# A one-core audio tower: tokens numbered clip by clip across the partitions, and the state's decay moved from GpSimd to VectorE

### What does this kernel compute?

```python
blocks = x.reshape(64, 47, 16, 256)                          # after padding
w = softmax(blocks @ w_proj_w + w_proj_b, over the 16 rows)
wmean = sum(w * blocks); wvar = sum(w * (blocks - wmean) ** 2); bmax = blocks.max(rows)
h = layernorm(concat(wmean, sqrt(wvar), bmax) @ s_proj_w + s_proj_b) + pos_emb
q, k, v = projections of layernorm(h)
state = decay * state + (1 - decay) * softmax_over_heads(q . k) * v     # token after token in a clip
h = h + layernorm((q * state + sigmoid(q * aug_param)) @ Wo + bo)
h = h + shared_ffn(layernorm(h)) ; the routed experts' sum is added to the first 8 tokens
```

### What does the change do?

Tokens are now numbered clip-major: partition 2c holds the even block of clip c and partition 2c+1 the odd one, so that a tile's rows of a clip lie on neighbouring partitions. The transfers lose the outer dimension of two: token rows are one transfer with 64 outermost rows, block rows four of 16 clips each, position rows and stores one transfer where there were two. The views of the state, the first tokens' columns, the padding tile and the count of routed tokens follow the new order. The product of the even state with the decay goes from GpSimd to VectorE, at the start of the period.

```diff
-    token = (p[:, None, None] % CLIPS) * NBLK + 2 * t + p[:, None, None] // CLIPS
+    token = (p[:, None, None] // 2) * NBLK + 2 * t + p[:, None, None] % 2
...
             def load_token_rows(tile):
                 t, p, n = tile
                 done(sp, "maxed8", tile, 2)
-                sp.dma_start(xt[p][:], x[:, bass.ds(2 * t * BLOCK, 2 * BLOCK), :].rearrange("b (tl r) d -> tl b (r d)", tl=2)).then_inc(xt_in[p], 16)
+                sp.dma_start(xt[p][:], x[:, bass.ds(2 * t * BLOCK, 2 * BLOCK), :].rearrange("b r d -> b (r d)")).then_inc(xt_in[p], 16)
 
             def load_first_rows():
                 for part in range(Q):
                     cols = slice(part * JR * D, (part + 1) * JR * D)
-                    sp.dma_start(xt[0][:, cols], x[:, 0:2 * BLOCK, :].rearrange("b (tl r) d -> tl b (r d)", tl=2)[:, :, cols]
+                    sp.dma_start(xt[0][:, cols], x[:, 0:2 * BLOCK, :].rearrange("b (tl r) d -> b tl (r d)", tl=2)[:, :, cols]
                                  ).then_inc(first_in[part] if part < Q - 1 else xt_in[0], 16)
 
             def load_block_rows(tile):
                 t, p, n = tile
                 done(sp, "summed", tile, 2)
                 for s in range(ST):
-                    tl, bh = s // 2, s % 2
-                    src = x[bh * BL:(bh + 1) * BL, bass.ds((2 * t + tl) * BLOCK, BLOCK), :]
+                    src = x[s * BL // 2:(s + 1) * BL // 2, bass.ds(2 * t * BLOCK, 2 * BLOCK), :]
                     sp.dma_start(xx[p][:, 0, s * JR * D:(s + 1) * JR * D],
-                                 src.rearrange("b (q j) d -> b q (j d)", q=Q)).then_inc(xx_in[p], 16)
+                                 src.rearrange("b (q j) d -> b q (j d)", j=JR)).then_inc(xx_in[p], 16)
 
             def load_last_token_rows(tile):
 
...
             def load_pos(tile):
                 t, p, n = tile
                 done(sp, "posb", tile, 2)
-                for tl in range(2):
-                    sp.dma_start(pos[p][tl * CLIPS:(tl + 1) * CLIPS, :],
-                                 a["L0_tok_pos_emb"][bass.ds(2 * t + tl, 1), :].broadcast_to([CLIPS, D])).then_inc(pos_in[p], 16)
-
-            def store(tile, steps=2):
+                both = a["L0_tok_pos_emb"][bass.ds(2 * t, 2), :].rearrange("(a t) d -> a (t d)", a=1)
+                sp.dma_start(pos[p][:], both.broadcast_to([CLIPS, 2 * D])).then_inc(pos_in[p], 16)
+
+            def store(tile):
                 t, p, n = tile
                 done(sp, "h3ed", tile)
-                for tl in range(steps):
-                    sp.dma_start(out[:, bass.ds(2 * t + tl, 1), :].rearrange("b t d -> b (t d)"),
-                                 h3[p][tl * CLIPS:(tl + 1) * CLIPS, :]).then_inc(stored[p], 16)
+                sp.dma_start(out[:, bass.ds(2 * t, 2), :].rearrange("b t d -> b (t d)"), h3[p][:]).then_inc(stored[p], 16)
+
+            def store_last(tile):
+                t, p, n = tile
+                done(sp, "h3ed", tile)
+                sp.dma_start(out[:, 2 * t:NBLK, :].rearrange("b t d -> b (t d)"), h3[p][0:P:2, :]).then_inc(stored[p], 16)
...
 
                 done(pool, "stated1", tile, 1)
                 done(pool, "stated0", tile, 1)
-                pool.tensor_tensor(carried[:], state[1 - tile[1]][:, :, CLIPS:P], decay[:], ALU.mult).then_inc(S["carriedd"], 1)
+                pool.tensor_tensor(carried[:], state[1 - tile[1]][:, :, 1:P:2], decay[:], ALU.mult).then_inc(S["carriedd"], 1)
 
             def spread_weights(tile):
 
...
                 done(pool, "h2ed", tile, 1)
                 pool.tensor_tensor(h1b[:], h1[tile[1]][:], att_b, ALU.add).then_inc(S["h1bed"], 1)
 
-            def decay_state(tile):
-                done(pool, "stated0", tile)
-                pool.tensor_tensor(decayed[:], state[tile[1]][:, :, 0:CLIPS], decay[:], ALU.mult).then_inc(S["decayedd"], 1)
-
             def period(at, k):
                 if at(5):
-                    decay_state(at(5))
                     residual_bias(at(5))
                 if at(4):
                     carry_state(at(4))
...
                 now, u_now = state[tile[1]], qvu[:, :].rearrange("p (c n) -> p c n", c=NC)
                 done(dve, "uTed", tile)
                 done(dve, "carriedd", tile)
-                dve.tensor_tensor(now[:, :, 0:CLIPS], carried[:], u_now[:, :, 0:CLIPS], ALU.add).then_inc(S["stated0"], 1)
+                dve.tensor_tensor(now[:, :, 0:P:2], carried[:], u_now[:, :, 0:P:2], ALU.add).then_inc(S["stated0"], 1)
+
+            def decay_state(tile):
+                done(dve, "stated0", tile)
+                dve.tensor_tensor(decayed[:], state[tile[1]][:, :, 0:P:2], decay[:], ALU.mult).then_inc(S["decayedd"], 1)
 
             def odd_state(tile):
                 now, u_now = state[tile[1]], qvu[:, :].rearrange("p (c n) -> p c n", c=NC)
                 done(dve, "decayedd", tile)
-                dve.tensor_tensor(now[:, :, CLIPS:P], decayed[:], u_now[:, :, CLIPS:P], ALU.add).then_inc(S["stated1"], 1)
+                dve.tensor_tensor(now[:, :, 1:P:2], decayed[:], u_now[:, :, 1:P:2], ALU.add).then_inc(S["stated1"], 1)
 
             def query_state(tile):
                 done(dve, "stated1", tile)
...
                 t, p, n = tile
                 done(dve, "downed", tile)
                 if not (isinstance(n, int) and n < 1):
-                    dve.wait_ge(stored[p], 32 * n)
+                    dve.wait_ge(stored[p], 16 * n)
                 dve.tensor_tensor(h3[p][:], bank[7][:, 0:D], h2[p][:], ALU.add).then_inc(S["h3ed"], 1)
 
             def period(at, k):
+                if at(5):
+                    decay_state(at(5))
                 if at(1):
                     dots(at(1), 0)
                 if at(5):
```

More of the change, by code:

```diff
@@ L55 @@
 C_SEL = C_LT4 + G * G
-C_END = C_SEL + PAIRS
+C_EVEN = C_SEL + PAIRS
+C_END = C_EVEN + 1
 MATS = [(6, D), (2, CH), (2, CH), (2, CH), (NC, D), (2, E + D), (2, D), (2, D), (NC,), (NC,)]
@@ L82, in constants @@
     c[:, C_SEL:C_SEL + PAIRS] = p[:, None] % PAIRS == np.arange(PAIRS)[None, :]
+    c[:, C_EVEN] = p % 2 == 0
     return c
@@ L272, in block_ready @@
             if is_tile(tile, TILES - 1):
-                eng.wait_ge(last_xx_in, 16 * 11)
+                eng.wait_ge(last_xx_in, 16 * 9)
             else:
@@ L326, in load_last_token_rows @@
                 done(sp, "maxed8", tile, 2)
-                sp.dma_start(xt[p][0:CLIPS, 0:valid], x[:, start:ROWS, :].rearrange("b r d -> b (r d)")).then_inc(last_xt_in, 16)
-                sp.dma_start(xt[p][0:CLIPS, valid:], zeros[:, valid:]).then_inc(last_xt_in, 16)
-                sp.dma_start(xt[p][CLIPS:P, :], zeros[:, :]).then_inc(last_xt_in, 16)
+                sp.dma_start(xt[p][0:P:2, 0:valid], x[:, start:ROWS, :].rearrange("b r d -> b (r d)")).then_inc(last_xt_in, 16)
+                sp.dma_start(xt[p][0:P:2, valid:], zeros[:, valid:]).then_inc(last_xt_in, 16)
+                sp.dma_start(xt[p][1:P:2, :], zeros[:, :]).then_inc(last_xt_in, 16)
             def load_last_block_rows(tile):
@@ L337, in load_last_block_rows @@
                 done(sp, "summed", tile, 2)
[L338 to L347, removed]
+                by_group = lambda rows_of: x[:, rows_of, :].rearrange("(s c) j d -> c s (j d)", s=ST)
+                cols = xx[p][:, 0, :].rearrange("p (s n) -> p s n", s=ST)
+                for q in range(Q - 1):
+                    sp.dma_start(cols[q:P:2 * Q, :, :], by_group(slice(start + q * JR, start + (q + 1) * JR))).then_inc(last_xx_in, 16)
+                sp.dma_start(cols[Q - 1:P:2 * Q, :, 0:left], by_group(slice(start + full, ROWS))).then_inc(last_xx_in, 16)
+                sp.dma_start(cols[Q - 1:P:2 * Q, :, left:], zeros[0:P // (2 * Q), 0:ST * (JR * D - left)]).then_inc(last_xx_in, 16)
+                for q in range(Q, 2 * Q):
+                    sp.dma_start(cols[q:P:2 * Q, :, :], zeros[0:P // (2 * Q), :]).then_inc(last_xx_in, 16)
             def load_pos(tile):
@@ L372, in window_of_loads @@
                 if at(6):
-                    store(at(6), 1 if is_tile(at(6), TILES - 1) else 2)
+                    store_last(at(6)) if is_tile(at(6), TILES - 1) else store(at(6))
                 if at(0):
@@ L409, in _ @@
                     for p in range(2):
-                        sp.wait_ge(stored[p], 32 * 2)
+                        sp.wait_ge(stored[p], 16 * 2)
                     sp.dma_start(first8[:], out[0, 0:E, :]).then_inc(first8_in, 16)
@@ L420, in _ @@
                 window_of_loads(window(k), k)
-            sp.wait_ge(stored[0], 32 * (TILES // 2))
-            sp.wait_ge(stored[1], 32 * (TILES // 2) - 16)
+            for p in range(2):
+                sp.wait_ge(stored[p], 16 * (TILES // 2))
             sp.wait_ge(final_dve, 1)
@@ L461, in add_pos @@
                     pool.wait_ge(stats_in, 32)
-                pool.wait_ge(pos_in[p], 32 * (n + 1))
+                pool.wait_ge(pos_in[p], 16 * (n + 1))
                 done(pool, "h1ed", tile, 1)
@@ L641, in evacuate_z @@
```

(5 more changed lines are left out.)

### What did one profiled run look like?

One profiled execution on the slowest core, in us unless ns is written; L12 is line 12 of the kernel. 1 busy time (PEld: TensorE's weight loads), 2 busy tenths in 40 slices (PEclk: granted clock), 3 DMA queues, 4 the chain that ended last, 5 costly groups with the idle time before them and its releaser, 6 DMA issues.

```text
span 1460.8 us, 10106 instructions
## 1 busy us (share of the span) xinstructions
PE 570.7 (39%) x2530; PEld 321.2 (22%) x2530; DVE 519.2 (36%) x1609; ACT 352.2 (24%) x712; POOL 280.7 (19%) x474
## 2 busy tenths in 40 slices
PE   0005323532514505315235054153250450538958
PEld 0002112211312303113123032131130220315524
DVE  1112412531523504415225145053251350547664
ACT  0103203312303303113123032131230320316422
POOL 0001211311211202112112022021120220215412
PEclk9998656756757757667577576675775765769989
DMA  2621332222231231322322312312223123135100
GB/s 73 207 91 70 99 99 75 77 85 81 68 92 64 79 99 45 90 79 65 90 74 71 99 59 78 98 48 88 78 67 96 60 80 97 49 104 165 41 9 1
DMA packets 40551, 116.49 MB, mean 80 GB/s; under 512 B 17412, under 2 KB 24020, under 8 KB 36948
## 3 DMA queue, kind: packets, MB, share of 16 engines
q1 hardware_dynamic: 40532, 116.27, 25.4%
HBM read 112.84 MB, written 3.09 MB: 79 GB/s over the span
## 4 chain that ended last, share of the span: by engine, by line
DMA 57%; SPq 13%; DVE 12%; PE 8%; another core or an unknown queue 4%; issue 4%; ACT 1%; POOL 1%; DVEq 0%; ACTq 0%; POOLq 0%
DMA xt<-in_x 53%; DVE product L989 6%; SPq L318 5%; DMA xx<-in_x 3%; SPq L368 3%; PE psum L788 3%; PE psum L824 2%; SPq L360 2%; SPq L309 1%; DVE bn L1025 1%; SPq L353 1%; PE psum L924 1%; SPq L390 1%; DMA xt<-in_zeros 1%
## 5 line engine op out<-in xcount | busy, mean ns | idle before, releaser
L989 DVE CUSTOM_DVE_ANT_0 product<-xt,psum,wproj_b 128x256 f32<-128x256 f32 x384 | 161.8, 477 | 855.5 <-DMA xt<-in_x 850.3
L788 PE MATMUL psum<-mats,aT 128*128 128x512 f32 x288 | 174.7, 740 | 671.9 <-DVE state L1083 671.1
L788 PEld LDWEIGHTS psum<-mats,aT 128*128 128x128 f32 x288 | 60.9, 227 | 747.0 <-issue 422.6
L604 ACT ACTIVATE psum<-rows 128x256 f32<-128x256 f32 x24 | 9.3, 387 | 690.5 <-DVE half_tanh L1108 690.5
L447 POOL TENSOR_TENSOR carried<-state,decay 128x256 f32<-128x256 f32 x24 | 17.4, 727 | 709.9 <-DVE state L1083 709.9
L748 PE MATMUL psum<-xx,spread 128*32 128x512 f32 x768 | 93.5, 630 | 152.1 <-POOL spread L453 152.1
L564 ACT ACTIVATE xx<-xx 128x4096 f32<-128x4096 f32 x24 | 86.9, 3619 | 129.8 <-DMA xx<-in_x 129.7
L771 PE MATMUL psum<-mats,stats 128*128 128x256 f32 x288 | 74.7, 414 | 5.7 <-ACT stats L589 5.1
L748 PEld LDWEIGHTS psum<-xx,spread 128*32 128x32 f32 x768 | 23.4, 115 | 218.0 <-POOL spread L453 154.0
L771 PEld LDWEIGHTS psum<-mats,stats 128*128 128x128 f32 x288 | 57.8, 206 | 21.0 <-ACT stats L589 12.5
L824 PE MATMUL psum<-mats,late 128*128 128x256 f32 x192 | 57.8, 455 | 0.0
(11 more groups left out here) (157 smaller groups left out, 1012.7 us busy)
## 6 DMA issues: line engine op xcount, KB each, us to landing
xx<-in_x SPq DMA_DIRECT2D x92, 512.0 KB, 14.0
xt<-in_x SPq DMA_DIRECT2D x22, 2048.0 KB
pos<-in_L_tok_pos_emb SPq DMA_DIRECT2D x48, 64.0 KB, 10.5
tower_out<-h SPq DMA_DIRECT2D x47, 64.0 KB, 2.0
mats<-in_mats SPq DMA_DIRECT2D x1, 2828.0 KB, 58.9
xt<-in_x SPq DMA_DIRECT2D x4, 512.0 KB
xt<-in_experts SPq DMA_DIRECT2D x1, 2048.0 KB, 11.2
weight<-expo SPq DMA_DIRECT2D x96, 2.0 KB, 10.7
```

Source lines behind the costliest of these rows:

```text
L788: last = pe.matmul(to, aT[:, c, :], w[:, c, :], start=(c == 0), stop=(c == 1))
L989: last = dve.tensor_tensor_reduce(out=product[:, j, :], in0=xt[p][:, c * D:(c + 1) * D], in1=wproj_p[:, 0:D], scale=1.0, scalar=wproj_b[:, ...
```

### What were the times without the change?

| what | before |
|---|---|
| time, median of 3 (range) | 1462.21 us (1459.61 to 1464.24) |
| the profiled execution: time, span | 1462.6 us, 1460.8 us |
| busy: PE, VectorE, ScalarE, GpSimd | 570.7, 519.2, 352.2, 280.7 us |
| mean granted TensorE clock | 0.725 |
| VectorE idle ahead of the dots (L989) | 855.5 us, of it 850.3 us put down to DMA `xt<-in_x` |
| chain that ended last: DMA `xt<-in_x` | 53% of the span |
| bytes over the DMA queues, their share of 16 engines | 116.49 MB, 25.4% (371 us) |

### What did the forecast say?

It took VectorE's wait for a token load bound to two DMA engines as the bound, with VectorE's own work setting the period afterwards: 105 us start-up, 19 periods of 22.4 us (426 us) and a 138 us tail give 669 us, range 635 to 725.

### Did it help?

Faster: a run takes 55.8% less time than it did.

The changed kernel took 646.2 us (median of 4 runs, 645.76 to 647.13), the kernel before, beside it, 1461.76 us. The ratio is 0.4421, with a 95% interval of 0.4413 to 0.443. These lines are from the page of the changed kernel: span, busy time, granted clock and DMA share in 40 slices, the queue, the shares of the chain that ended last, and two of its costliest groups.

The account below looks back on a forecast made before the run.

Parts of the forecast that it names:

- 105 us of start-up: Before the fifth period, holding only weights and set-up after the change: a rough estimate of 105 us.
- 19 periods of 22.4 us: From the fifth period to the last tile's dots: 19 steady periods, 426 us in all.
- tail of 138 us: From the last tile's dots to the span's end: 138 us, claimed to stay unchanged.
- Two engines, read from the share: Token load before the change: a DMA share of 0.13 at 53 GB/s means two engines of sixteen carry it.
- 16 or more outermost rows: Large transfers after the change: 64 outermost rows for the token load, 16 or more left to every other large one.
- period of 57.8 us: Steady part before the change: 37.15 us of VectorE waiting for token rows, the rest 20.6 us almost without a gap.
- The landing, 8 to 11 us after the issue: Token load, issued some 12 us into a period: lands 8 to 11 us later, just about when the next begins.
- The period, 22.4 us: Steady period after the change: 20.6 us of VectorE's work, about 0.4 us of decay, about 1.4 us of waits.
- VectorE's own work, 20.6 us: VectorE's part of a steady period besides the token wait: 20.6 us, which sets the period once the wait nearly vanishes.
- rests of waits: Waits remaining in each steady period after the change: about 1.4 us.
- The decay on VectorE: Product of even state and decay, moved from GpSimd to VectorE: adds about 0.4 us to each period.
- Matmuls fit if their clock recovers: TensorE in the shorter period: matmuls fit if denser work restores their clock; TensorE or load ending last gives 24.5 us, 709 us.

### Why was the prediction right?

The forecast was 669 us with a range of 635 to 725; 646.2 us were measured. Its mechanism (the wait for a load bound to two DMA engines goes, and VectorE's own work sets the period) holds, and its sum (105 us of start-up, 19 periods of 22.4 us and a tail of 138 us) was 22.8 us too long.

**The main cause.** The token load had two outermost rows and so ran on two of sixteen DMA engines; VectorE waited for it some 37 us in a steady period of some 58 us, 850.3 us in the run. The change leaves 12.7 us of that wait, and the time falls by 816 us. With only this load put into two transfers of 64 rows in the old kernel, nothing else of the change in it, the kernel took 712.12 us; with the whole change but the load cut into 62 and 2 clips, which two engines carry, it took 1443.9 us. How many engines carry this one transfer is thus both enough for most of the gain (753 us) and needed for it. By stages, 159.3 us of the gain lie ahead of the fifth period, 656.3 us in the 19 periods to the last tile's dots, and none in the tail.

**Two engines, read from the share.** The forecast took a DMA share of 0.13 at 53 GB/s for two engines. That was right: the cut at 62 clips brought back a share of 0.12 at 52 GB/s. Its condition, 16 or more outermost rows, is too broad, though: 62 rows are more than 16 and get two engines, and a load cut into 57 and 7 clips showed a share of 0.20, about three, and took 1194.35 us. What counts by these runs is a divisor of the outermost rows that is at most 16 (2 of 62, 3 of 57), not their number. The forecast's period of 57.8 us is a wait of 37.15 us plus 20.6 us of work; the two rows of dots that it names are 58.2 us apart, with a wait of 37.61 us. Its sum does not use this.

**The landing, 8 to 11 us after the issue.** It was 8.2 us. Many rows alone do not give that: when the load was cut so that each part wrote to one half of the partitions, a part landed after 12.1 us, the period was 24.55 us and the time 715.71 us; cut into even and odd partitions, with the same reads as those two transfers of 64 rows, a part landed after 7.1 us and the time was 651.92 us. The forecast did not see this condition. It met it because the new numbering writes all 128 partitions in one transfer. In the old numbering a block of all clips fills partitions 0 to 63 or 64 to 127, so its two transfers of 64 rows each write to one half, and the 712.12 us above carry that cost. The forecast also took it for granted that the other loads keep their rate. The block rows do not: with all engines busy they move at 254 GB/s, at 408 in the old numbering. That lies off VectorE's path here, and its cause stays open.

**The period, 22.4 us.** This is the term that was mis-sized: it measured 21.2 us, and 19 times 1.2 us are the 22.8 us by which the sum was long. VectorE's own work, 20.6 us, was right. The decay was put at 0.4 us and holds 0.57 us. The rests of waits were put at 1.4 us and hardly exist: the load lands some 1.4 us before the next dots, and the only idle time of VectorE in a period is the 0.26 us that the 20.6 us contained already.

**The decay on VectorE.** The forecast priced it as a cost, which was right: with the decay back on GpSimd the kernel took 635.23 us, 11 us less than with the whole change, at a period of 20.54 us. While VectorE waited for rows, the same move should have cost nothing, since it would have fallen into the wait (no run tried it); now that VectorE sets the period, the 0.57 us show in every period.

**Matmuls fit if their clock recovers.** They did: TensorE is busy for 77 of 85 us of the steady part. The granted clock was 0.56 in the part of a period in which all compute engines waited (744 to 778 us before) and is 1.00 in the steady part after; the first projection of a period, 3.75 us before, takes 1.98 us.

**Start-up and tail.** The start-up to the fifth period was put at 105 us, and it measured 104.98 us, where it took 264.24 us before. That it would shrink follows from the mechanism; that it came so close is luck, as the estimate was worked out from no row. The tail of 138 us measured 137.9 us.

### What carries over to other kernels?

When an engine waits for a large load, compare the DMA share in a stretch where this load is alone with 1/16: a share of 0.13 is two engines, and rearranging the transfer so that the outermost size of both sides is a multiple of 16 (64 rows to 64 or 128 partitions here) was worth 753 of 1465 us in the old numbering alone. Then see that each transfer writes over the whole width of partitions and not to one half, which made 7.1 against 12.1 us to landing here, and read what the queue moves while its share is about 1: the same full engines moved anything from 221 to 442 GB/s. And price each part of a change where the bound will be afterwards: work put on an engine that waits today is paid for when the wait is gone.

### What was not expected of the hardware?

A transfer of 62 rows was as slow as one of two (52 GB/s, share 0.12). Two transfers of 1 MB to one half of the partitions each took 12.1 us to land, those to even and odd partitions 7.1 us, with all sixteen engines busy in both (shares of 1.09 and 1.04). Block rows that write to all partitions moved at 254 GB/s in the new numbering and at 408 in the old one, with the engines full in both.

And behind a load on two engines, the issue of the transfers that followed took longer. The four small transfers of softmax weights of one period, before, with the change, and with the change but its token load cut at 62 clips (start us, us to issue):

```profile
734.79 19.28 SPq L368 DMA_DIRECT2D weight<-expo  x4
...
308.23 2.60 SPq L369 DMA_DIRECT2D weight<-expo  x4
...
533.26 19.39 SPq L372 DMA_DIRECT2D weight<-expo  x4
```
